# Two score passes in eight array tiles each for a self-attention with 16 heads of 8

### Which function is being tuned?

```python
# 16 sequences of 64 tokens, width 128, 16 heads of 8
xn = layernorm(x)
q = rope(xn @ Wq.T + bq) * 8 ** -0.5      # per head [16, 16, 64, 8]
k = rope(xn @ Wk.T + bk)
v = xn @ Wv.T + bv
attn = softmax(einsum('bhsd,bhtd->bhst', q, k), axis=-1)
out = einsum('bhst,bhtd->bhsd', attn, v)
x = x + out @ Wo.T + bo
# then cross attention (8 heads of 64, context 96 wide) and 8 experts, top 2, plus 2 shared
```

### What was edited?

Scores are computed twice. The first pass multiplies unmasked queries by masked keys, with each group of heads in its own 32 rows of the array, and each of two sequences in its own 64 columns: eight tiles, with results in four banks. VectorE takes only the maxima, of all four banks. TensorE transposes the maxima, ScalarE copies them, and the second pass forms transposed scores in the same four banks: a product of a row of -1 with the maxima, then keys times masked queries added onto it. ScalarE writes the exponentials straight to the operand of the weighted sums, which now run in tiles of 64 rows and 32 columns. The query mask for quad 0 and the key mask for quad 1 move from VectorE to GpSimd, and the program orders change. The zeroed operand of cross attention takes over space of the exponentials.

```diff
-        qG = sb("qG", [D, G, T])
+        qG = sb("qG", [D, HG, T])
         kM = sb("kM", [D, B, HG, S])
-        VM = sb("VM", [P, 2, NT, G, 2, 32])
+        VM = sb("VM", [P, NT, G, HG, 32])
...
+        ms = sh[:, :, :].rearrange("p r c -> p (r c)").rearrange("p (k c) -> p k c", c=P)
+        mT = ex[:, 0:2, :].rearrange("p n (i b s) -> p n i b s", i=HG, b=2)
...
-        NPT = 6
+        NPT = 8
         PT = sb("PT", [P, NPT, BLK * S])
-        PTx = sb("PTx", [P, 2, BLK, 2, S])
+        PTx = PT[:, 0:4, :].rearrange("p n c -> p (n c)").rearrange("p (r c j s) -> p r c j s", r=2, c=BLK, j=2)
...
+        pv2 = ctx.enter_context(nc.psum_tensor("pv2", [P, 2, 512], f32))
+        bank = [ctx.enter_context(nc.psum_tensor(f"bank{i}", [P, 512], f32)) for i in range(6)]
+        bank = bank[0:4] + [pv2[:, 0, :], pv2[:, 1, :]] + bank[4:6]
+        qbank = lambda g: bank[g]
+        sbank = lambda p: bank[p % 3]
+        tbank = lambda p: bank[3 + p % 2]
...
             def mask_q(quad):
 
                 pool.wait_ge(q_rotated, quad + 1)
-                nc.gpsimd.tensor_tensor(qG[:, :, quad * QT:(quad + 1) * QT],
-                                        qr[:, quad % 2, :].unsqueeze(1).broadcast_to([D, G, QT]),
-                                        mask_g.unsqueeze(2).broadcast_to([D, G, QT]), ALU.mult).then_inc(q_masked, 1)
+                nc.gpsimd.tensor_tensor(
+                    qG[:, :, quad * QT:(quad + 1) * QT].rearrange("p i (b s) -> p b i s", s=S),
+                    qr[:, quad % 2, :].rearrange("p (b s) -> p b s", s=S).unsqueeze(2).broadcast_to([D, 4, HG, S]),
+                    mask_h4.unsqueeze(1).unsqueeze(3).broadcast_to([D, 4, HG, S]), ALU.mult).then_inc(q_masked, 1)
...
+            def copy_mT(quad):
+
+                for pp in range(2):
+                    act.wait_ge(mT_full, 2 * quad + pp + 1)
+                    nc.scalar.copy(mT[:, pp].rearrange("p i b s -> p (i b s)"), qbank(pp)[:, :]).then_inc(mT_copied, 1)
+
             def exponentials(u):
-                act.wait_ge(s_sub, u + 1)
-                if u >= NE:
-                    act.wait_ge(t_full, u - NE + 1)
-                nc.scalar.activation(ex[:, u % NE, :], sh[:, u % 2, :], ACT.Exp,
-                                     scale=SCALE1 if u < NU1 else SCALE2).then_inc(e_ready, 1)
...
+
+                act.wait_ge(shifted_full, u + 1)
+                if u == 0:
+                    act.wait_ge(aw_lo, 2)
+                if u >= NPT:
+                    act.wait_ge(pv_full, (u - NPT) // 4 + 1)
+                nc.scalar.activation(PT[:, u % NPT, :], qbank(u % 4)[:, :], ACT.Exp, scale=SCALE1).then_inc(e_ready, 1)
...
+            for quad in range(4):
+                copy_mT(quad)
+                for g in range(G):
+                    exponentials(4 * quad + g)
+                if quad == 0:
                     copy_v(0)
...
+                    copy_cv(0)
+                    copy_cv(1)
+                    chunk_float16(0)
+                if quad == 1:
                     copy_v(1)
...
+                    bias_ot(0)
+                    copy_cv(2)
+                    chunk_float16(1)
+                    chunk_float16(2)
+                if quad == 2:
+                    bias_ot(1)
+                    copy_cv(3)
+                    chunk_float16(3)
+                    chunk_float16(4)
+                    chunk_float16(5)
+            copy_kx(4)
+            copy_xnT(2, 0)
+            bias_ot(2)
+            copy_xq(0)
+            copy_kx(5)
+            copy_kx(6)
+            bias_ot(3)
...
+            def maxima(u):
+
+                quad, g = u // 4, u % 4
+                if u == 0:
+                    dve.wait_ge(zeroed, 1)
+                if g == 0 and quad:
+                    dve.wait_ge(mT_full, 2 * quad)
+                dve.wait_ge(first_full, u + 1)
+                nc.vector.reduce_max(ms[:, :, 32 * g], qbank(g)[:, :].rearrange("p (c t) -> p c t", t=S),
+                                     AX.X).then_inc(max_ready, 1)
...
+                    maxima(4 * quad + g)
+                if quad == 0:
+                    rest_xnT(1)
                     rotate(1)
...
+                if quad == 1:
                     rotate(2)
...
+                    divide_ot(0)
...
+                if quad == 2:
+                    rotate(3)
                     divide_ot(1)
...
+                if quad == 3:
                     add_x2(0)
                     statistics(2, x2_sb)
...
+                    divide_ot(2)
                     normalise(2, x2_sb)
                     rest_xnT(2)
...
+            divide_ot(3)
+            shift(0)
+            shift(1)
+            sums(0)
...
+            def first_scores(quad):
+
+                pe.wait_ge(q_rotated, quad + 1)
+                pe.wait_ge(k_masked, quad + 1)
+                if quad == 0:
+                    pe.wait_ge(kx_free, 1)
+                for pp in range(2):
+                    for b2 in range(2):
+                        b = 4 * quad + 2 * pp + b2
+                        for g in range(G):
+                            if quad and not pp and not b2:
+                                pe.wait_ge(e_ready, 4 * (quad - 1) + g + 1)
+                            r = slice(32 * g, 32 * (g + 1))
+                            t = (2 * pp + b2) * S
+                            ins = mm(qbank(g)[b2 * S:(b2 + 1) * S, pp * HG * S:(pp + 1) * HG * S],
+                                     qr[r, quad % 2, t:t + S], kM[r, b].rearrange("p i t -> p (i t)"),
                                      start=True, stop=True)
...
+                            if pp and b2:
+                                ins.then_inc(first_full, 1)
+
+            def transpose_max(quad):
+
+                pe.wait_ge(max_ready, 4 * quad + 4)
+                for pp in range(2):
+                    for i in range(HG):
+                        ins = nc.tensor.transpose(qbank(pp)[:, i * P:(i + 1) * P], ms[:, pp * HG + i, :], ident)
+                    ins.then_inc(mT_full, 1)
+
+            def shifted_scores(quad):
+
+                pe.wait_ge(mT_copied, 2 * quad + 2)
+                pe.wait_ge(q_masked, quad + 1)
+                for pp in range(2):
+                    for b2 in range(2):
+                        for g in range(G):
+                            mm(qbank(g)[b2 * S:(b2 + 1) * S, pp * HG * S:(pp + 1) * HG * S],
+                               minus_one[32 * g:32 * g + 1, :], mT[32 * g:32 * g + 1, pp, :, b2, :],
+                               start=True, stop=False, skip_group_check=True)
+                    for b2 in range(2):
+                        for g in range(G):
+                            r = slice(32 * g, 32 * (g + 1))
+                            t = (2 * pp + b2) * S
+                            ins = mm(qbank(g)[b2 * S:(b2 + 1) * S, pp * HG * S:(pp + 1) * HG * S],
+                                     kr[r, quad % 2, t:t + S], qG[r, :, quad * QT + t:quad * QT + t + S],
+                                     start=False, stop=True, skip_group_check=True)
+                            if pp and b2:
+                                ins.then_inc(shifted_full, 1)
+
...
             def attend(quad):
 
 
-                pe.wait_ge(t_copied, 4 * quad + 4)
+                pe.wait_ge(e_ready, 4 * quad + 4)
                 if quad % 2 == 0:
                     b, n = misc(f"v_{quad // 2}")
                     pe.wait_ge(misc_free[b], n + 1)
...
                 else:
                     pe.wait_ge(pv_copied, quad)
                 for pp in range(2):
+                    for i in range(HG):
+                        for b2 in range(2):
+                            r = slice(b2 * S, (b2 + 1) * S)
+                            for g in range(G):
+                                ptg = PT[r, (4 * quad + g) % NPT, :].rearrange("p (q i s) -> p q i s", q=2, i=HG)
+                                mm(pv2[32 * g:32 * (g + 1), b2, pp * S:(pp + 1) * S],
+                                   VM[r, 2 * quad + pp, g, i, :], ptg[:, pp, i, :], start=(i == 0),
+                                   stop=(i == HG - 1), skip_group_check=True)
+                for i in range(HG):
                     for b2 in range(2):
-                        tile = 2 * quad + pp
-                        col = (2 * pp + b2) * S
-                        for a in range(2):
-                            for g in range(G):
-                                ptg = PT[:, (4 * quad + g) % NPT, :].rearrange("p (c s) -> p c s", s=S)
-                                mm(pvb[32 * g:32 * (g + 1), col:col + S], VM[:, b2, tile, g, a, :],
-                                   ptg[:, (2 * pp + a) * 2 + b2, :], start=(a == 0), stop=(a == 1),
-                                   skip_group_check=True)
-                for a in range(2):
-                    for g in range(G):
-                        ptg = PT[:, (4 * quad + g) % NPT, :].rearrange("p (q a t) -> p q a t", q=2, a=2)
```

(233 more changed lines are left out.)

318 lines of the change are left out of this document (76 added, 242 removed).

### What does the profiler show before the change?

How to read it: one execution, slowest core, us unless ns; L and a number is a source line. 1 busy time by engine, 2 the same in 40 slices (tenths; PEclk the granted TensorE clock), 3 DMA queues, 4 the chain that set the end, 5 groups by cost and what they waited for, 6 DMA issues and landing times.

```text
span 190.5 us, 4163 instructions
## 1 busy us (share of the span) xinstructions
PE 164.9 (87%) x1599; PEld 103.2 (54%) x1599; DVE 134.9 (71%) x279; ACT 115.6 (61%) x227; POOL 81.7 (43%) x78
## 2 busy tenths in 40 slices
PE   7567984999999789849999799997998799999992
PEld 2134442666657436625757688653664466666661
DVE  3378998969998626986184554888787987556642
ACT  2138169796788385648779975653649344555450
POOL 1359570746445100763152540075443455544540
PEclk9999999999999999996999999999999999999997
DMA  5990000022221300100000000000000001000001
GB/s 138 280 307 0 0 5 0 0 66 73 59 55 33 104 0 3 59 13 2 10 0 3 2 3 0 0 3 2 0 3 2 0 3 34 21 0 3 2 3 55
DMA packets 6900, 6.43 MB, mean 34 GB/s; under 512 B 736, under 2 KB 5312, under 8 KB 6880
## 3 DMA queue, kind: packets, MB, share of 16 engines
q1 hardware_dynamic: 6480, 5.63, 10.4%
q10 hardware_dynamic: 400, 0.53, 1.0%
HBM read 5.63 MB, written 0.52 MB: 32 GB/s over the span
## 4 chain that ended last, share of the span: by engine, by line
PE 52%; DVE 16%; ACT 14%; issue 7%; POOL 5%; DMA 3%; POOLq 1%; DVEq 0%; ACTq 0%
PE bank L930 6%; PE bank L1006 6%; PE bank L932 6%; PE bank L931 6%; DVE xn_sb L638 4%; PE bank L1175 4%; PE bank L1037 4%; PE bank L1100 4%; ACT Vx L487 3%; PE bank L1110 3%; DMA x_sb<-x_dram 3%; PE bank L1179 2%; POOL rstd L310 2%; PE bank L1159 2%; ACT ex L460 2%
## 5 line engine op out<-in xcount | busy, mean ns | idle before, releaser
L339 POOL TENSOR_TENSOR qG<-qG 128x512 f16<-128x512 f32 (+1 forms) x26 | 30.1, 1156 | 38.5 <-ACT qG L527 38.3
L520 ACT ACTIVATE qG<-bank 128x512 f32<-128x512 f32 (+1 forms) x28 | 16.7, 597 | 24.4 <-PE bank L932 24.4
L798 DVE TENSOR_TENSOR qG<-bank,qG 128x512 f32<-128x512 f32 (+1 forms) x28 | 19.3, 690 | 13.0 <-PE bank L932 11.5
L695 DVE TENSOR_REDUCE mx<-bank 128x8 f32<-128x512 f32 x24 | 16.3, 680 | 6.1 <-PE bank L1022 4.5
L527 ACT CAST qG<-qG 128x512 f16<-128x512 f32 (+1 forms) x28 | 17.1, 612 | 5.5 <-DVE qG L802 3.5
L460 ACT ACTIVATE ex<-sh 128x512 f32<-128x512 f32 x24 | 15.2, 632 | 6.7 <-DVE sh L698 6.6
L1006 PE MATMUL bank<-kM,qG 128*64 128x256 f32 x128 | 16.9, 390 | 1.4 <-DVE qG L679 1.4
L1175 PEld LDWEIGHTS bank<-wd_sb,qG 128*128 128x128 f16 (+1 forms) x224 | 14.7, 98 | 6.2 <-ACT qG L527 0.7
L698 DVE TENSOR_TENSOR sh<-bank,mx 128x512 f32<-128x512 f32 x24 | 16.6, 692 | 1.6 <-ACT ex L460 0.8
L1175 PE MATMUL bank<-wd_sb,qG 128*128 128x128 f16 (+1 forms) x224 | 17.1, 219 | 0.6 <-ACT qG L527 0.6
L802 DVE TENSOR_TENSOR qG<-bank,qG 128x512 f32<-128x512 f32 x22 | 15.2, 691 | 0.8
(11 more groups left out here) (131 smaller groups left out, 380.5 us busy)
## 6 DMA issues: line engine op xcount, KB each, us to landing
stage<-w_gate_dram SPq DMA_DIRECT2D x3, 256.0 KB, 7.0
stage<-w_up_dram SPq DMA_DIRECT2D x3, 256.0 KB, 2.6
stage<-w_down_dram SPq DMA_DIRECT2D x3, 256.0 KB, 3.0
x_sb<-x_dram SPq DMA_DIRECT2D x2, 256.0 KB, 6.2
out_dram<-x_sb SPq DMA_DIRECT2D x2, 256.0 KB, 2.3
ctxT_sb<-ctxT_dram ACTq DMA_DIRECT2D x1, 384.0 KB, 5.0
sel_sb<-selector_dram SPq DMA_DIRECT2D x1, 352.0 KB, 6.8
qG<-attn_w_dram SPq DMA_DIRECT2D x1, 320.0 KB, 6.3
```

Of the source, the lines that this page charges most:

```text
L339: nc.gpsimd.tensor_tensor(hs[0:r, u % 2, 1, :], hh[0:r, u % 2, :], hs[0:r, u % 2, 0, :], ALU.subtract).then_inc(h_lo, 1)
L520: nc.scalar.activation(sg[0:r, u % 2, :], gbank(u)[0:r, :], ACT.Silu).then_inc(sg_ready, 1)
L695: link(nc.vector.reduce_max(mx[:, u % 2, :], v, AX.X))
L798: nc.vector.tensor_tensor(dst, ubank(u)[0:r, :], sg[0:r, u % 2, :], ALU.mult).then_inc(hu_ready, 1)
```

### How long did it take before?

| before | |
|---|---|
| time, median of 2 runs | 194.06 us (193.54 to 194.58) |
| the profiled execution | 192.25 us |
| its span | 190.5 us |
| mean granted TensorE clock | 0.985 |
| PE busy | 164.9 us (87%) |
| DVE busy | 134.9 us (71%) |
| ACT busy | 115.6 us (61%) |
| POOL busy | 81.7 us (43%) |
| DVE subtraction of the maximum | 16.6 us for 24, mean 692 ns |
| ACT copy of transposed exponentials, self-attention | 9.2 us for 16, mean 585 ns |
| first score matmuls of self-attention start | 19.48 us |
| last maximum of self-attention starts | 60.83 us |

### What happened to the run time?

Change in run time: +8.7%.

The changed kernel takes 210.89 us (median of 11 runs, 206.94 to 213.64); the kernel before takes 192.04 us over 10 runs (191.41 to 194.58). The ratio is 1.087, 95% interval 1.080 to 1.094: slower by 8.7%. The forecast was 194.6 us with a range of 187 to 202. The profiled execution has a span of 208.2 us, against 190.5 before, and a mean granted clock of 0.929 against 0.985.

What follows compares the result with a forecast made beforehand. Self-attention's serial quad chain was taken to bound: quad 0 ends near 28 us, three quads of 12 reach 64, cast at 65.5, 1 us late, about half won back; net +0.5 on 194.1 gives 194.6 us, range 187 to 202.

Steps and rivals of the forecast that it cites:

- The change takes real work away: Self-attention: half the transpositions return as transposed maxima, saving 5 us on TensorE; sixteen subtractions, 11 us, leave VectorE.
- The sequence of a quad, 12 us against 8.8: Self-attention: four units become a serial chain on four shared banks, 12 us a quad against 8.8 before.
- The weighted sums, 2.4 us: Self-attention on TensorE: 2.4 times the instructions in twice the tiles take 2.4 us a quad, against 2.15 before.
- small products bound by issue: Self-attention rival: small matmuls limited by issue lengthen each quad by 2 us, to 202; slower by over 2% had 0.30.
- The first scores start 1.3 us earlier and quad 0 ends near 28 us: Start of self-attention: first scores begin 1.3 us earlier, the query mask having left VectorE; quad 0 ends near 28 us.
- The cast of the normalised activations at 65.5, 1 us late: Hand-over to cross attention: the cast follows one 1.3 us key copy after the last exponential, at 65.5 against 64.45 before.
- About half of that is won back: After the cast: without leftover exponentials and copies on ScalarE, about half of the 1 us delay returns; net +0.5 us.
- feed-forward unchanged: Feed-forward, after the attention parts: claimed to take the same time as before.
- The range, up to 202: Whole kernel: range 187 to 202 us, the upper end being each quad 2 us longer.
- The strongest way to the other side, a quad in 10 us: Self-attention rival: tiles overlap well and filler work runs early, 6 us off, to 188; faster by over 2% had 0.32.

### Why was the prediction wrong?

**Main cause.** The kernel went from 192.0 to 209.8 us (median of all runs 210.9) chiefly because the change ties each group of four units (a quad) into one serial sequence on four shared score banks: first scores, maxima, transposed maxima, weighted sums of the quad before, second scores, exponentials, and only then the next first scores. From the first maximum to that of the thirteenth unit 39.0 us passed instead of 30.8, and TensorE stood idle for 8.6 of them instead of 3.0. With the maximum and all that serves it left out (first pass, maxima, their transposition and copy, the product that subtracts them) the kernel took 198.5 us, 11.2 us less. That run removes work together with waiting, so it prices the whole first half of the sequence. That it is chiefly waiting is read from the traces: in that stretch of 39.0 us VectorE is busy 4.2 us less than before and ScalarE 1.8 us less. TensorE is busy 2.7 us more, so a third of the 8.2 us lost there is not idle time of its own. How much the shared banks cost and how much TensorE's program order, no run separates: a kernel with the same work and enough banks to overlap two quads wasn't tried.

**Second cause, not foreseen.** Casts of expert weights that were spread between self-attention units were gathered in front of the first cross exponentials. Two of them kept both staging buffers occupied until 89.9 us, so the next chunk's transfer was issued only at 91.8; ScalarE waited 3.52 us for it, with the exponential and GpSimd's division behind it. With three casts moved into ScalarE's idle time the kernel took 206.2 us, 3.5 less; on the kernel without the maximum the same move was worth 5.0 us. With both edits it took 193.6 us, 16.2 of 17.7 us back.

**Third, small.** TensorE, idle more often, was granted 1.2 GHz in the start of cross attention (0.51 of full speed from 73 to 80 us, 0.50 from 97 to 107). With products added there whose results nobody reads, on top of both edits, the time fell from 193.6 to 191.7 us.

Point by point:

- *"The change takes real work away", 5 us of it transpositions on TensorE.* The sizes were near, the balance was not drawn. Per quad the two score passes take 3.0 us by their starts instead of the 4.2 reckoned for before, the transpositions 1.0, but the weighted sums 2.36 instead of 2.15. So work did leave TensorE; by starts I estimate about 1.9 us a quad, for a quad's score passes, transpositions and sums took 4.1, 2.3 and 1.9 us before. Yet over the kernel TensorE is busy 166.3 us against 164.9, because more of it ran at the lower clock: 5.5 us of it from 73 to 80 us and 8.0 from 97 to 107, at half speed.
- *The sequence of a quad, 12 us against 8.8.* Right in mechanism and in size where nothing disturbed it: 11.8 us, with maxima 2.54, transposed maxima 1.02, weighted sums 2.36, second scores 2.04, exponentials 2.08. The eight tiles do overlap as reckoned: 16 products of 256 columns in about 1.1 us. It was mis-sized for the other two intervals: 12.7 us (no loss there, 13.1 before) and 14.5.
- *The weighted sums, 2.4 us.* Their products took that, but with 96 of them a quad TensorE ran into gaps that no semaphore explains, of 2.32, 1.37 and 1.35 us. TensorE's rows after show two of them:

```profile
53.58 0.42 PE L1108 MATMUL pv<-PT,consts_sb 64*32 64x128 f32 x8 [2.32 <-issue]
...
84.05 0.35 PE L1100 MATMUL pv<-PT,VM 64*32 64x64 f32 x17 [1.35 <-issue]
```

  The first of them lies inside the third interval between maxima, the 14.5 us. The program grew from 4163 to 5418 instructions, which suggests waits for instructions, but the trace does not show it: of the transfers of the queue of kind "instruction", none lies inside one of the three gaps (51.26 to 53.58, 65.09 to 66.46, 82.70 to 84.05); one lies within 1.3 us ahead of each. The cause stays open, and no run prices the gaps.
- *The other way to a slower kernel, small products bound by issue, 2 us a quad and 202 us.* Not what happened: the weighted sums took the 2.4 us forecast for them, one product about every 20 ns outside the gaps above. That the kernel came out slower is no merit of this step.
- *The first scores start 1.3 us earlier and quad 0 ends near 28 us.* They started 0.9 us earlier, at 18.54, but the first exponentials ended at 30.6. The four normalising instructions ahead of the maxima took 3.12 us instead of 1.11, beside GpSimd's memset and query mask, so the maxima gained only 0.24 us. Then TensorE did the projection of the second quad's queries and keys before it transposed the maxima.
- *The cast of the normalised activations at 65.5, 1 us late.* This is the step that failed first. It came at 74.16, 8.7 us after the forecast. The sum was 28 for the end of quad 0, three quads of 12, and 1.5 to the cast. Measured: quad 0's exponentials ended at 30.6 (2.6 us more), those of the last quad at 71.6, so three quads took 41.1 (5.1 more), and the cast followed 2.5 later (1.0 more). The 12 us held for one quiet interval; the third, 14.5 us, holds the gap of 2.32 us, and a value product and a first pass at 1.2 GHz, and the last quad holds its own gap of 1.37 us. On the way to the cast then stand the third quad's weighted sums, a 1.80 us memset on GpSimd behind them, and the inverse deviation behind that.
- *About half of that is won back, as ScalarE has less left over; feed-forward unchanged.* The second half is right (95.2 us both times). The first is the second step that failed, and as dear: instead of 0.5 us won, another 8.0 were lost, 5.3 of them in the stretch of the casts and 2.7 before it, where the query projections ran at 1.2 GHz. The two steps, 8.7 and 8.5 us, make up the miss: the span grew by 17.7 us, not by 0.5. (The forecast also started from 194.1 us, the median of two runs; ten gave 192.0.)
- *The range, up to 202.* It covered a quad 2 us longer than forecast and nothing in cross attention. The order of the casts was in the diff. No row was read for when each staging buffer would come free.
- *The strongest way to the other side, a quad in 10 us.* Only without the maximum did a quad take 9.2 to 10.6 us. Even then the kernel was 3.4% slower until the casts were moved.

With the weighted sums moved behind the second scores (same instructions) the kernel took 212.0 us and gained nothing, for on TensorE they then stood before the next first scores. TensorE's program order is part of the chain: in the quiet quad, too, the next first scores started the moment TensorE was through with the products ahead of them.

On packing, the Trainium skill, "TensorEngine Tiling (Array Packing)", section "PSUM Bottleneck", says that tiles speed up TensorE but not the reading of its results. The trace agrees: scores for four banks took 1.1 us, their four maxima still 2.5 and their four exponentials 2.1.

The clock's fall follows idle time in the rows: granted 0.66 of full speed, by windows of TensorE, from 70 to 80 us, the stretch that holds waits of 2.46 and 1.52 us with little work around them.

```profile
70.00:80.00 10.00, 6.03 (x17) 0.66 0.00 0
80.00:90.00 10.00, 6.95 (x230) 1.00 0.01 3
90.00:100.00 10.00, 6.35 (x48) 0.84 0.27 80
100.00:110.00 10.00, 8.45 (x41) 0.64 0.04 11
```

The Trainium skill, "TensorE: Matmul & The Clock Gate", section "What's actually happening", has two states, 1.2 and 2.4 GHz, by how busy the engine was of late. The trace agrees: a query product of 512 columns starts every 0.43 us at the one and about every 0.22 at the other.

### What carries over to other kernels?

Before packing small products more densely, count the banks: if one set of banks must serve two passes with another engine between them, the pipeline turns into a chain, and its length per step (11.8 us here) has to be compared with the interval of the old pipeline (8.8), not with the work saved. When a program order is rewritten, follow also the work that was merely placed in its gaps: three casts in the wrong place cost 3.5 to 5.0 us, about a quarter of the loss. A late cast costs twice here: it holds the staging buffer, so the next transfer starts late, and the critical exponential stands behind that transfer in ScalarE's program.

### What did the runs show of the hardware?

- Products of 64 rows by 32 columns and 64 columns moved, eight tiles at a time, start about 20 ns apart: 124 instructions, two per product, in 1.2 us. In 8 tiles 16 products of 256 columns took 1.12 us; two tiles took 1.08 us for four of them.
- Runs of such small products meet gaps without any releaser, in the kernel after of 2.32, 1.37 and 1.35 us. They move with the program: 1.53, 1.49 and 1.62 us in the kernel with the sums moved, 1.64, 1.72 and 0.94 us in the one without the maximum. Not every run has one: the sums of the first quad after went through in 2.36 us. The trace of the kernel before shows none.
- Added work can pay: 21 products of no use, 0.43 us each, made a kernel 1.9 us faster; the granted clock stood at 1.00 from 55 to 75 us, where it was 0.72 and 0.76. Seven such products before the maxima of the first thirteen units did not raise the clock there and delayed them by 2.6 us.
- VectorE's four normalising instructions took 1.11 us with GpSimd idle and 3.12 us beside GpSimd's memset and mask. In the kernel with the sums moved the later four took 1.12 us with GpSimd idle, where after they took 1.99 beside an addition. The two engines seem to share something; no run isolates it.
